# Moving gate work, halving projections and changing who adds the bias in an eight-core gated delta rule kernel

### What does this kernel compute?

```python
x = x + 0.5 * ffn(layernorm(x))          # complex linear map, + bias
x = x + attn(layernorm(x))
x = x + 0.5 * ffn(layernorm(x))

def attn(x):                             # H = 16 heads of Kd = 64, T = 2048
    q, k, v = (causal_dwconv(x @ W.T, c_w, c_b) for W in (Wq, Wk, Wv))   # 4 taps
    g, beta = log_sigmoid(x @ Wg.T), sigmoid(x @ Wb.T)                   # per head
    k = k / max(norm(k), 1e-12); q = q * Kd ** -0.5
    for t in range(T):                   # per head, S is 64x64
        delta = outer(v_t, k_t) - outer(S k_t, k_t)
        S = exp(g_t) * S + b_t * delta
        o_t = S q_t
    return o @ Wo.T

def ffn(x):
    re, im = split(x, 2)
    return concat(re @ WR.T - im @ WI.T + bias_real, re @ WI.T + im @ WR.T + bias_imag)
```

### What was edited?

- The FFN bias is no longer added to R by GpSimd. A matmul of a row of ones with the bias row opens each FFN half in PSUM.
- In the chain, projections are issued in halves of four matmuls: one half between the S q and k u products, two halves behind the update. The Y V products of the next chunk stand ahead of the latter.
- The next slab's gate logits and gates stand in P's wait for the scatter, its squares and gate sums in P's pipeline, its key norms at the end of it.
- The decayed keys are made by GpSimd, not VectorE; most of GpSimd's work in P begins only when VectorE's block inverses are done.
- The last slab's W, N, T, F follow written lists, with W in PSUM banks 3 and 4. Steps of M and P are in another order. The chain's last state update is left out.

```diff
 def pe_ffn_half(e, m, s, f, i, half, bank):
+    e.matmul(m.pp[bank], m.ones[:], m.c_fbias[:, half * 512:half * 512 + 512], start=True, stop=False)
     for j in range(8):
...
-                      w[:, (j % 4) * 512:(j % 4) * 512 + 512], start=(j == 0), stop=(j == 7))
+                      w[:, (j % 4) * 512:(j % 4) * 512 + 512], start=False, stop=(j == 7))

-def pool_bias(e, m, s, k, i):
-    r = m.Rt[i % (NRE if k else NRA)]
-    e.wait_ge(s.nrm[k], i + 1)
-    e.tensor_add(r[:], r[:], m.c_fbias[:]).then_inc(s.bias[k // 2], 1)

+def pe_projection_half(e, m, s, sl, n, half):
+    g = USE_AT["B", 24 * sl + n, 0]
+    if half == 0:
+        e.wait_ge(s.wl[g % RING], 16 * (g // RING + 1))
+        pe_bank_evicted(e, s, sl, n - 3)
+    for j in range(4 * half, 4 * half + 4):
+        mm = e.matmul(m.pp[tile_bank(sl, n)], m.wring[g % RING][:, j * 128:(j + 1) * 128],
+                      m.x2s[:, j * 512:(j + 1) * 512], start=(j == 0), stop=(j == 7))
+    if half == 1:
+        mm.then_inc(s.qkT, 1)

+def pe_solved_values(e, m, s, ch):
+    y, v = m.inv(ch, YB), m.unit(m.vtm, ch)
+    for h in range(H):
+        e.matmul(hs(m.pp[0], h), hs(y, h), hs(v, h), start=(h < 2), stop=False,
+                 skip_group_check=True)

 def pe_chain(e, m, s, sl):
...
         if nx < NSLAB:
-            pe_projection(e, m, s, nx, n)
+            pe_projection_half(e, m, s, nx, EARLY + 3 * chl // 2, chl % 2)
+        else:
+            pe_behind(e, m, s, trailing(GAP.get(ch, "")))
         e.wait_ge(s.dA, at(D_A, ch, "ue"))
...
+        if chl + 1 < SLAB:
+            pe_solved_values(e, m, s, ch + 1)
         if nx < NSLAB:
-            if chl == 0:
-                pe_gate_logits(e, m, s, nx)
-            elif chl == 2:
-                pe_key_norms(e, m, s, nx)
+            if chl == 1:
+                pe_gate_terms(e, m, s, nx)
             elif chl == 3:
-                pe_gate_terms(e, m, s, nx)
-            elif chl == 4:
                 pe_gate_columns(e, m, s, nx)
-            if chl % 2 == 0:
-                pe_projection(e, m, s, nx, n + 1)
+            for u in (3 * chl + 1, 3 * chl + 2):
+                pe_projection_half(e, m, s, nx, EARLY + u // 2, u % 2)
         else:
-            pe_behind(e, m, s, trailing(ch))
+            pe_behind(e, m, s, trailing(UPDATE.get(ch, "")))

 def pe_invert(e, m, s, sl):
     pe_prep(e, m, s, sl)
     if sl + 1 < NSLAB:
-        for n in range(4):
+        for n in range(3):
             pe_projection(e, m, s, sl + 1, n)
+        pe_gate_logits(e, m, s, sl + 1)
+        pe_projection(e, m, s, sl + 1, 3)
...
 def dve_inverse(e, m, s, sl):
...
-        if k <= SLAB:
-            if sl + 1 < NSLAB:
-                dve_conv(e, m, s, sl + 1, 3 + k)
-            dve_keys(e, m, s, c0 + k - 1)
+        if k <= SLAB and sl + 1 < NSLAB:
+            dve_conv(e, m, s, sl + 1, 3 + k)
+            if k == 1:
+                dve_gate_sums(e, m, s, sl + 1)

 def act_invert(e, m, s, sl):
     act_prep(e, m, s, sl)
     if sl + 1 < NSLAB:
-        act_conv(e, m, s, sl + 1, 0)
+        for n in range(3):
+            act_conv(e, m, s, sl + 1, n)
...
     scatter(e, m, s, sl, 0, 1)
     if sl + 1 < NSLAB:
-        for n in range(1, 4):
-            act_conv(e, m, s, sl + 1, n)
+        e.wait_ge(s.sV, done(S_V, sl + 1))
+        act_gates(e, m, s, sl + 1)
+        act_conv(e, m, s, sl + 1, 3)

 def act_inverse(e, m, s, sl):
...
             act_conv(e, m, s, sl + 1, 4 + k)
+            act_square(e, m, s, sl + 1, k)
...
+    if sl + 1 < NSLAB:
+        act_key_norms(e, m, s, sl + 1)

+def pool_decayed_keys(e, m, s, ch):
+    e.wait_ge(s.rA, at(R_A, ch, "km"))
+    e.tensor_mul(gv(m.unit(m.khat, ch)), gv(m.ktm[ch % SLAB][:]), m.col(ch, 1)).then_inc(s.kV, 1)

 def pool_invert(e, m, s, sl):
...
+    e.wait_ge(s.sV, at(S_V, sl, "yb") if sl == 0 else done(S_V, sl + 1))
+    for n in range(3, EARLY):
+        if n < 7:
+            pool_scaled_keys(e, m, s, c0 + n - 3)
+            pool_off_blocks(e, m, s, sl, [n + 1])
+        elif n < 11:
+            pool_scaled_keys(e, m, s, c0 + n - 3)
+            pool_decayed_keys(e, m, s, c0 + n - 7)
+        if nx < NSLAB:
+            pool_edge(e, m, s, nx, n)
+    for ch in range(c0 + 4, c0 + 8):
+        pool_decayed_keys(e, m, s, ch)

+GAP = {26: "W12a", 28: "W13a", 29: "F12a", 30: "W14a", 31: "F13a"}
+UPDATE = {24: "F11a", 25: "F11b", 26: "W12b", 28: "T12 W13b", 29: "F12b", 30: "W14b T13"}
+END = "F13b W15a W15b T14 F14a F14b T15 F15a F15b"
```

More of the change, by code:

```diff
@@ L62, in by_slab, with trailing, step_bank, bank_users @@
     return behind(sl, last if sl + 1 == NSLAB else middle)
[L65 to L79, removed]
+def trailing(names):
+    return [(x[0], int(x[1:3]), int(x[3:] == "b")) for x in names.split()]
+def step_bank(step):
+    kind, p, half = step
+    return (3 if kind == "W" and p >= LAST else 5) + half
+def bank_users(bank):
     every = [x for sl in range(1, NSLAB) for x in behind(sl, " ".join(BEHIND))]
-    every += [x for v in range(2 * LAST + 2, NCH + 5) for x in trailing(v)]
-    return [x for x in every if x[0] in "WF" and x[2] == half]
-BANK_USERS = [bank_users(half) for half in range(2)]
+    every += trailing("W12a W12b W13a W13b W14a W14b W15a W15b "
+                      "F12a F12b F13a F13b F14a F14b F15a F15b")
+    return [x for x in every if x[0] in "WF" and step_bank(x) == bank]
+BANK_USERS = {bank: bank_users(bank) for bank in (3, 4, 5, 6)}
 LN_V = "h0 h1 aggr".split()
@@ L141, in __init__ @@
         self.gfac = a("ffn_factors_loaded")
-        self.hbl = a("bias_loaded")
-        self.hb = a("half_bias_pool")
-        self.bias = [a("ffn%d_bias_added_pool" % f) for f in range(2)]
+        self.bias = a("ffn_bias_loaded")
         self.fwT = a("ffn_weight_pe")
@@ L283, in sbuf @@
         self.vst = sb("vst", (128, 8 * TSLAB), BF16)
-        self.ksq = [al("ksq%d" % i, (128, TSLAB), BF16, o1, 12384 + i * 1024) for i in range(8)]
+        self.ksq = [al("ksq%d" % i, (128, TSLAB), BF16, (self.xln[0] + self.xTt)[i // 2], i % 2 * 1024)
+                    for i in range(8)]
         self.ztmp = [al("ztmp%d" % i, (48, TSLAB), F32, o1, 20576 + i * 2048) for i in range(2)]
@@ L316, in sbuf @@
         self.ipb = [al("ipb%d" % i, (128, 512), BF16, o1, 14336 + i * 1024) for i in range(4)]
-        self.ipt = [al("ipt%d" % i, (128, 512), BF16, o1, (18944, 20576)[i]) for i in range(2)]
+        self.ipt = [al("ipt%d" % i, (128, 512), BF16, o1, 8192 + i * 1024) for i in range(2)]
         self.Sm = sb("Sm", (128, 512))
@@ L441, in pe_front @@
     pe_ffn_weights(e, m, s)
+    e.wait_ge(s.zero, ZEROS)
+    e.wait_ge(s.bias, 16)
     e.wait_ge(s.fwV, 8)
@@ L544, in pe_m_products @@
 def pe_m_products(e, m, s, sl):
+    if sl > 0:
+        pe_bank_evicted(e, s, sl, 21)
+        pe_behind(e, m, s, behind(sl, "W0a"))
+        pe_bank_evicted(e, s, sl, 22)
+        pe_behind(e, m, s, behind(sl, "W0b"))
     e.wait_ge(s.cvV, done(CONV_V, 24 * (sl + 1)))
@@ L668, in pe_inverse @@
             pe_projection(e, m, s, sl + 1, 4 + k)
-        elif k < 3:
-            pe_behind(e, m, s, behind(sl, ("T3", "F3a", "F3b")[k]))
+        elif k == 1:
+            pe_behind(e, m, s, behind(sl, "T3"))
+        elif k == SLAB + 3 and sl + 1 < NSLAB:
+            pe_key_norms(e, m, s, sl + 1)
 def pe_bank_free(e, s, step):
-    users = BANK_USERS[step[2]]
+    users = BANK_USERS[step_bank(step)]
     n = users.index(step)
@@ L726, in pe_chain @@
     e.wait_ge(s.rA, done(R_A, SLAB * (sl + 1)))
+    if sl > 0:
+        e.wait_ge(s.dA, at(D_A, SLAB * sl - 1, "ue"))
+    pe_solved_values(e, m, s, SLAB * sl)
     for ch in range(SLAB * sl, SLAB * sl + SLAB):
[L728 to L734, removed]
+        chl = ch % SLAB
+        w, kh = m.inv(ch, XB), m.unit(m.khat, ch)
         if ch > 0:
@@ L778, in tensor_program @@
         stage[st](e, m, s, n)
-    for v in range(NCH, NCH + 5):
-        pe_behind(e, m, s, trailing(v))
+    pe_behind(e, m, s, trailing(END))
 def dve_stats(e, m, s, k, i, half):
@@ L913, in dve_m_products @@
         e.wait_ge(s.dT, done(D_T, SLAB * sl))
+    dve_behind(e, m, s, behind(sl, "W0a W0b"))
     for ch in range(SLAB * sl, SLAB * sl + SLAB):
@@ L987, in dve_invert @@
     else:
-        dve_behind(e, m, s, behind(sl, "W3a W3b F1a F1b F2a F2b"))
+        dve_behind(e, m, s, behind(sl, "F1b F2a F2b"))
     dve_inverse(e, m, s, sl)
@@ L1019, in dve_behind @@
             e.wait_ge(s.woT, 8 * p + 4 * half + 4)
-            e.tensor_add(r, r, m.pp[5 + half]).then_inc(s.woV, 1)
+            e.tensor_add(r, r, m.pp[step_bank(("W", p, half))]).then_inc(s.woV, 1)
             e.wait_ge(s.woV, 2 * p + half + 1)
@@ L1062, in vector_program @@
         stage[st](e, m, s, n)
-    for v in range(NCH, NCH + 5):
-        dve_behind(e, m, s, trailing(v))
+    dve_behind(e, m, s, trailing("F13b W15a W15b F14a F14b F15a F15b"))
 def act_rstd(e, m, s, k, i):
@@ L1152, in act_square @@
 def act_square(e, m, s, sl, ct):
+    e.wait_ge(s.ffT[0], 2 * NTT)
+    if sl > 1:
```

(66 more changed lines are left out.)

118 lines of the change are left out of this document (55 added, 63 removed).

### What does the profiler show before the change?

The page is one execution under the profiler, slowest core; times in us unless marked ns, Lnnn a source line. Parts: engine busy times, 40 slices in busy tenths (PEclk is TensorE's granted clock), DMA queues, the critical chain, the costliest instruction groups (busy, mean ns, idle before and its releaser), DMA issues.

```text
span 894.1 us, 25025 instructions; the slowest of 8 cores (877.5 to 894.1 us)
## 1 busy us (share of the span) xinstructions
PE 682.0 (76%) x9072; PEld 356.8 (40%) x9072; DVE 610.4 (68%) x977; ACT 384.5 (43%) x757; POOL 269.8 (30%) x329
## 2 busy tenths in 40 slices
PE   3877667958769778796697888967978788576786
PEld 3433332314325435352354343533544434145542
DVE  5566627895769577779694686796957855944352
ACT  2366645424325354462353443623545444233242
POOL 5566611123601121464001113650011333500131
PEclk9999989995569799999896898988969887696699
DMA  8479989641144262240736122305461211064001
GB/s 224 127 186 213 279 224 233 139 139 37 17 46 130 53 131 69 69 99 19 98 116 192 49 73 65 93 24 73 128 204 49 83 10 21 1 117 121 3 26 71
DMA packets 139287, 90.59 MB, mean 101 GB/s; under 512 B 109956, under 2 KB 114228, under 8 KB 138006
## 3 DMA queue, kind: packets, MB, share of 16 engines
q1 hardware_dynamic: 120480, 79.44, 32.8%
q0 software_dynamic: 1792, 9.03, 7.6%
q10 hardware_dynamic: 16896, 0.53, 1.1%
HBM read 74.33 MB, written 32.05 MB: 119 GB/s over the span
## 4 chain that ended last, share of the span: by engine, by line
PE 40%; DVE 25%; issue 16%; ACT 6%; POOL 5%; DMA 4%; ACTq 2%; DVEq 1%; SPq 0%; POOLq 0%
PE ps L482 10%; PE ps L692 7%; PE ps L426 5%; DVE cacc L853 4%; DVE cacc L850 4%; DVE xtmp L958 3%; POOL R L1356 3%; PE ps L571 2%; PE ps L564 2%; DVE xs L962 2%; DMA scr_r<-R 2%; POOL xln L1348 2%; ACTq L1666 1%; DVE lnst L790 1%; DMA scr_t<-xb 1%
## 5 line engine op out<-in xcount | busy, mean ns | idle before, releaser
L482 PE MATMUL ps<-x2s,wring 128*128 128x512 bf16 x768 | 201.1, 413 | 19.9 <-DVE kq L856 15.9
L482 PEld LDWEIGHTS ps<-x2s,wring 128*128 128x128 bf16 x768 | 73.5, 104 | 119.4 <-issue 55.2
L1484 POOL TENSOR_TENSOR Sm<-Sm,cols 128x512 f32<-128x512 f32 x32 | 33.8, 1057 | 224.3 <-DVE Sm L1034 156.7
L1356 POOL TENSOR_TENSOR R<-R,cfbias 128x1024 f32<-128x1024 f32 x32 | 68.2, 2131 | 85.7 <-ACT xln L1273 83.1
L1134 ACT ACTIVATE tails<-ps 128x3 f32<-128x3 f32 x96 | 16.5, 172 | 179.6 <-PE ps L482 138.4
L850 DVE SCALAR_TENSOR_TENSOR cacc<-ps,cconvw,cacc 128x510 f32<-128x510 f32 x96 | 71.2, 742 | 24.8 <-ACT tails L1134 18.9
L426 PE MATMUL ps<-wR,xTt 128*128 128x512 bf16 x256 | 72.1, 408 | 14.3 <-DVE R L822 5.8
L1416 POOL COPY cacc<-edges 128x3 f32<-128x3 f32 x96 | 22.8, 250 | 190.5 <-DVE kq L856 178.9
L853 DVE SCALAR_TENSOR_TENSOR cacc<-ps,cconvw,cacc 128x511 f32<-128x511 f32 x96 | 72.0, 750 | 10.0
L692 PE MATMUL ps<-wring,oT 128*128 128x512 bf16 x256 | 70.4, 425 | 8.2 <-DVE R L822 8.2
L822 DVE SCALAR_TENSOR_TENSOR R<-ps,R 128x512 f32<-128x512 f32 x64 | 43.9, 689 | 46.7 <-PE ps L426 46.7
(11 more groups left out here) (132 smaller groups left out, 1324.5 us busy)
## 6 DMA issues: line engine op xcount, KB each, us to landing
wring<-scr_w SPq DMA_DIRECT2D x120, 256.0 KB, 4.1
R<-x SPq DMA_DIRECT2D x16, 512.0 KB, 10.6
scr_r<-R SPq DMA_DIRECT2D x16, 512.0 KB, 11.5
R<-scr_r SPq DMA_DIRECT2D x16, 512.0 KB, 8.0
out<-R SPq DMA_DIRECT2D x16, 512.0 KB, 4.2
scr_x2t<-x2b SPq DMA_DIRECT2D x3, 1024.0 KB, 15.1
x2s<-scr_x2t SPq DMA_DIRECT2D x3, 1024.0 KB, 4.8
scr_w<-wk POOLq DMA_DIRECT2D x4, 512.0 KB, 8.9
```

Of the source, the lines that this page charges most:

```text
L482: mm = e.matmul(m.pp[tile_bank(sl, n)], slot[:, j * 128:(j + 1) * 128], m.x2s[:, j * 512:(j + 1) * 512], start=(j == 0), stop=(j == 7))
L1356: e.tensor_add(r[:], r[:], m.c_fbias[:]).then_inc(s.bias[k // 2], 1)
```

### What were the times without the change?

| | |
|---|---|
| time, median of 3 (range) | 891.98 us (891.0 to 892.33) |
| the profiled execution's own time | 895.7 us |
| its span on the slowest core (all cores) | 894.1 us (877.5 to 894.1) |
| busy: TensorE, VectorE, ScalarE, GpSimd | 682.0, 610.4, 384.5, 269.8 us |

### What was predicted before the run?

It took GpSimd's bias chain, then TensorE and transfers, to pace the front, and the serial path, then VectorE, the chunk chain. Terms -7, -15, -6, -3 and +4 summed to -27 us: 865 us, range 842 to 889.

### Faster or slower?

Faster: a run takes 2.9% less time than it did.

The changed kernel takes 865.12 us (864.47 to 866.67, four executions), the kernel before 891.49 us beside it: a ratio of 0.9707, 95% interval 0.9689 to 0.9725. That is 26.4 us less, and within 0.2 us of the forecast sum. The sum came out, but several of its terms did not.

The account below looks back on a forecast made before the run.

Parts of the forecast that it names:

- The chunk chain: Chunk chain of three slabs: half a projection in the gap and gate work leaving save 5 us a slab, -15 us.
- VectorE as the chain's next bound: Chunk chain: VectorE's 42 us busy in 58, less the gate sums, bound next, so 5 us for each slab.
- The front: FFN front: without GpSimd's bias addition some 1 us in each of 13 tiles goes, store waits return about half: -7 us.
- The inverse pipeline: Inverse stage: VectorE gives up eight key products but gets gate sums, ScalarE gets squares; -2 us a slab, -6 us.
- Bias matmuls behind the front: Behind the front: 32 added bias matmuls of about 0.26 us, half of them exposed, cost +4 us.
- The last slab: Last slab: its own order of steps saves 3 us.

### Why the forecast of 865 us came out, and which of its steps did not

The forecast was -27 us in all and 26.4 us were measured, but that was luck: an overlooked gain of 23 us and overlooked costs of 26 lie nearly level, and the chain's larger gain covers what the front and the inverse pipeline did not give. The kernel became faster in two places. VectorE's block inverses no longer run beside GpSimd, which took 23.4 us out of the four slabs; and the chunk chains lost 31.6 us, by the shorter wait in the gap between the S q and k u products and by the gate work that left.

- **The chunk chain, forecast -15 us, by the serial path through the gap.** The path was the right one, the term less than half of what was measured: the three chains lost 31.6 us, and 11.9 us came back between a chain and the next slab's M, 19.7 us in all. The forecast expected up to 1 us a chunk from half a projection in the gap, and gate logits and key norms as 4.4 us of TensorE, and cut both to 5 us a slab because of VectorE, though its 42 busy us in a stretch of 58 left more room. In slab 1 the wait between u's eviction and the product that reads it fell from 11.1 to 5.4 us. With the other half projection put back into the gap the chains grow by 13.8 us and the kernel by some 10. With the gate work alone put back the first three steps of the chains (a step goes from one chunk's W S product to the next) grow by 17 us, and P's pipelines give 11 back. The kernel took 21 us more, but some 14 of them are a stall in the fourth and fifth steps, where TensorE waits 3.92 us for VectorE's key norms; the kernel before waits 1.96 us there. What the forecast left out is ScalarE: gates, squares and key norms stood there ahead of the eviction that the chain waits for (u was done at 489.51 us, its eviction began at 491.21), 2.4 us of that chain.
- **VectorE as the chain's next bound.** It does not bind the whole chain, only one step of slab 1's, the fifth: there the state update begins 5.1 us behind the product it waits for. But VectorE sets the hand-over, which was not in the sum: three convolutions, nine instructions of 0.75 us, stand behind the last state update in place of one convolution, so M starts 9.2 us after the chain in place of 5.2.
- **The block inverses, not in the sum at all.** The four stretches went from 97.7 to 74.3 us. The subtraction in them, with two operands in SBUF, fell from 716 to 351 ns; an addition beside it with one operand in PSUM stayed at 683 and 685 ns. With GpSimd's products alone put back beside them, 17 us are lost and the slowest subtraction is 1202 ns in place of 427. The means of 716, 491 and 351 ns, for both products and bias additions, products alone, and neither, show that the bias additions did their part too.
- **The front, forecast -7 us, from a tile 1 us shorter and half of it lost to the stores.** It gave nothing that was measured. A tile went from 6.24 to 5.92 us. A bias matmul put the two halves of a tile 2.16 us apart (110.23 to 112.39) in place of 1.73 (85.40 to 87.13), 0.43 us and not the forecast's 0.26, and the first tiles came 2.4 us later. VectorE's last addition of the front ends at 119.85 us, before at 119.91, so the gain was gone before the stores; what holds the last tiles is not shown. Slab 0's M starts at 203.3 us, before at 204.0. With the front's bias alone back on GpSimd the ratio to the kernel before is 0.9736 in place of 0.9707, within the uncertainty.
- **The inverse pipeline, forecast -6 us.** It gave 1.2 us. VectorE's key products did leave: with the gate work put back into the chain the pipeline takes 39.4 us in slab 0, before the change 42.3. The squares, gate sums and key norms that came in bring it to 43.1. The forecast named them and priced them too low.
- **Bias matmuls behind the front, forecast +4 us.** No place shows them: with the old order of steps M and P's head take 27.0 and 9.9 us in slab 1 with them, before the change 26.9 and 9.9 without.
- **The new order of the steps in M and P, not in the sum.** P's head, the stretch up to the block inverses, grew by 13.9 us over the slabs and M did not shrink, though its first and last steps were moved out. With the old order put back in the two middle slabs, P's head is 9.9 and 9.8 us again and the kernel 8 us faster than the change.
- **The last slab, forecast -3 us.** Its pipeline, chain and tail together lost 4.5 us, and its scatter grew by 2.7. A chain that takes 6.5 us longer lies between a pipeline and a tail that lost 11.

With gate work, gap and GpSimd's work all put back the kernel is 3.1%, 28 us, slower than before. Some 19 of these lie in the stall at the gate terms, which the change itself does not have; some 9 are left (an estimate) for the rest of the change taken together, and the order of the steps by itself measured 8. How the chain's gain divides between gap and gate work stays an estimate, as no run put the gate work back without the stall.

### What carries over to other kernels?

In a serial chain, look first at what stands in each engine's queue ahead of the instruction that the next step waits for: an eviction 1.70 us late on ScalarE was no part of the sum. When a run puts one part of a change back, compare its steps with the kernel before and not its total alone; here two thirds of what the gate work seemed to cost was a wait that the run itself brought in. Read the spread of one group's durations, not its mean alone: a most of 2061 ns beside a median of 390 pointed to an engine that held it up. When a change moves work out of a bound stage, price the places that receive it, since here half of the gain was paid back there.

### What did the runs show of the hardware?

GpSimd holds up VectorE where both operands of VectorE's instruction lie in SBUF. The subtraction of 2061 ns in the kernel before began at 404.56 us, 0.32 us after a bias addition of GpSimd had begun, and ended 0.17 us after that had ended; without GpSimd's work the longest takes 427 ns. FFN additions from PSUM in the same stretch keep 683 ns. The Trainium skill, SBUF — State Buffer, section "Who interferes with whom", calls the contention for the ports that the two engines share an exclusive lock; these times agree.

A matmul that contracts over one row only, the row of ones with the bias, put off its half by 0.43 us, where each of the eight full ones takes 0.22 us (1.73 us for eight).
